# Stacked key rows four apart and one key projection in a cross-attention block

## The chip, the cores and the metric

One Trainium2 chip, all 8 cores. Each core works on two of the 16 batch items and no core talks to another. The metric is the device time, in microseconds, of the slowest core. Lower is better.

## What is computed

A Perceiver block in fp32: cross-attention, then a Mamba-2 mixer with an MLP, then a mixture of experts. The change touches the cross-attention alone, which in the reference is (cut to what matters):

```python
q = layernorm(x) @ Wq.T + bq             # (16, 64, 128) tokens, 16 heads of 8
k = ctx @ Wk.T + bk                      # ctx is (16, 1601, 128)
v = ctx @ Wv.T + bv
p = softmax(q_h @ k_h.T / sqrt(8))       # for each head h, over the 1601 keys
x1 = x + concat_h(p @ v_h) @ Wo.T + bo
```

What follows takes x1 through the mixer (a scan over 64 tokens), the MLP and 8 experts of width 342, of which two count for each token.

## The kernel before, in words

The kernel is one program, with the instructions of each engine written out by hand and semaphores between them. The order of the attention's work on TensorE is a list of steps, `SCRIPT`, made by `script()`. ScalarE and VectorE walk the same list and do their part of each step in that order, so a step that one of them cannot do yet also holds what stands behind it. A core has two batch items and four head groups of four heads each, together eight **slots** (`slot_of`: slots 0 to 3 are item 0, slots 4 to 7 are item 1).

The steps, by their letters:
- `K b c` projects the keys of item b, chunk c of four (401 keys). ScalarE evicts them as bf16 `k_hi` and as fp32 `k_full` (L811), and GpSimd makes the bf16 rest `k_lo` (L404). For slot 0 alone there is a second projection, `g` (L578), with weights laid out so that its result is a finished stack after one ScalarE and one VectorE instruction (L800, L953).
- A key **stack** holds, for one slot, the rows k_hi, k_hi and k_lo of two heads side by side in each half of the partitions, so that one bf16 product of 50 rows gives a product of nearly fp32 quality against query rows hi, lo, hi. The rows are brought there by SyncE's DMAs, `stack(b)` (L342): six of 200 KB for each item, for all four groups at once, each into 16 adjacent partitions (`TERM_AT`). Two more rows of ones at 32 of each half take the shift of the softmax; they are copied in from `ones_rows` (L325). Item 1's keys go into the same `k_hi` and `k_lo`, so ScalarE's `keys(1, c)` waits until the six DMAs of item 0 have landed (`s_stack[0]`).
- `m s u`: max product u of 8 of slot s (L530), half of the heads by 401 keys. VectorE takes the row maximum of each (L1022). `row_max` (L1027) is then split into `shiftT`, by VectorE for slots 0 and 1 (L961, L963) and by GpSimd from slot 2 (L415, L418).
- `t s`: the query with its shift, through a transpose-like product (L536, L538), evicted by ScalarE to `q_sc` (L831).
- `S s r`: scores, keys on the partitions, round r of four (four tiles of 128 keys, the last round one tile of 65) into a pair of the four score banks (L604); ScalarE takes exp of all four tiles in one instruction, to fp32 (L842).
- `v b r`: values of item b, round r, as three bf16 products a tile (L488 to L490) of `ctx_hi`, `ctx_lo`, `wv_hi` and `wv_lo`; GpSimd and ScalarE make these splits (L395, L431, L437, L794).
- `P s r`: weighted sums (L626), fp32: the stationary side is 32 columns of values (four heads of 8, and a column of ones at either side), the moving side the exponentials, in a window of 192 columns and one of 64; four tiles go to four column groups of 32 in one bank. ScalarE copies the sums of a slot to `osum` (L857).
- `f`, `i`, `e`, `h`: products that add the four column groups up and spread the denominators (L548 to L563), with reciprocals of 256 columns on VectorE (L1034, L1038), and `w`: the output projection in four fp32 products (L571), after which L1046 makes x1.
- `D`: products on a tile of ones that only keep TensorE busy (L495).

Steps that write to PSUM, other than K, g, S and P, go round a ring of three banks (`NRING`), so each waits until the third one before it was emptied. Slot s's stream holds S, P and the max products of later slots; these products run about a slot and a half ahead, so those of slot 4, the first of item 1, stand in the middle of slot 2's stream and need the six DMAs of item 1.

All transfers stand on SyncE's queue in one order: x, the early weights, item 0's `ctx` in four chunks, `wkv`, `wq`, item 1's `ctx`, the ones, `stack(0)`, three experts' weights, `mid`, `rows`, `win`, `stack(1)`, and the rest.

## Time and profile before

| | us |
|---|---|
| median of 3 runs | 143.3 (142.92 to 144.09) |
| profiled execution: span of the slowest core (core 1) | 132.1 |
| spans of the other cores | 127.1 to 129.0 |
| profiled execution: around its span, if its own time is taken as the median of the runs | 11.2 |
| busy, core 1: TensorE 114.7, VectorE 79.8, ScalarE 68.1, GpSimd 55.7 | |

The span runs from the first to the last instruction of a core. No device time of the profiled execution itself is given, so the median of the runs stands for it, and the 11.2 us between the two lie before the first instruction and after the last. In the rows, PE is a matmul of TensorE and PEld its weight load, DVE is VectorE, ACT is ScalarE, POOL is GpSimd and SPq is SyncE's queue. An fp32 product is two matmul instructions. L12 is line 12 of the kernel.

### The profile page before, as it was taken

What the parts mean: (1) busy time and instruction counts of PE and PEld (TensorE: products, weight loads), DVE (VectorE), ACT (ScalarE), POOL (GpSimd) and SP (SyncE); (2) the same over time, 40 slices, a digit from 0 to 9 for tenths busy, and PEclk for the clock granted to TensorE, in tenths of its full rate; (3) what the DMA queues carried; (4) which work ended last, traced back from release to release, by engine and by line L of the source; (5) the groups of instructions that cost most, each with busy time, mean ns of one, the idle gap of its engine ahead of it and who ended that gap; (6) DMA issues with size and microseconds to landing.
All of it is one profiled execution on the core that took longest, in us unless ns stands there. A gap on an engine that the chain in (4) does not pass through costs nothing.

```text
span 132.1 us, 3511 instructions; the slowest of 8 cores (127.1 to 132.1 us)
## 1 busy us (share of the span) xinstructions
PE 114.7 (87%) x1319; PEld 78.5 (59%) x1319; DVE 79.8 (60%) x195; ACT 68.1 (52%) x136; POOL 55.7 (42%) x73
## 2 busy tenths in 40 slices
PE   6499995485993799999999998999979889899992
PEld 4254354332242464576766565776869678699992
DVE  6214889913469776544869997085443441598782
ACT  3036993613451156366667688393147418276560
POOL 1450289701439109044090955999247450120000
PEclk9999999955559555558999999999999999999999
DMA  4894009999609999845500032121000000000000
GB/s 69 195 290 146 11 0 154 118 130 315 241 0 145 122 139 296 257 155 165 161 36 5 0 111 62 49 71 40 0 5 0 0 0 0 5 2 0 5 2 20
DMA packets 4872, 11.63 MB, mean 88 GB/s; under 512 B 734, under 2 KB 2150, under 8 KB 4742
## 3 DMA queue, kind: packets, MB, share of 16 engines
q1 hardware_dynamic: 4856, 11.41, 37.5%
q8 instruction: 11, 0.18, 0.6%
q14 instruction: 5, 0.04, 0.1%
HBM read 8.78 MB, written 0.07 MB: 67 GB/s over the span
## 4 chain that ended last, share of the span: by engine, by line
PE 68%; DVE 16%; issue 5%; DMA 4%; POOL 2%; ACT 2%; SPq 1%; DVEq 0%; POOLq 0%
PE ps L626 11%; PE ps L530 10%; PE ps L589 8%; PE ps L604 5%; PE ps L765 4%; PE ps L578 4%; DMA ctx_in<-in_ctx 4%; DVE half_max L1022 3%; DVE q_m L1005 3%; DVE shiftT L963 2%; PE ps L751 2%; PE ps L668 2%; PE ps L757 2%; PE ps L752 2%; POOL pow_out L375 2%
## 5 line engine op out<-in xcount | busy, mean ns | idle before, releaser
L1022 DVE TENSOR_REDUCE half_max<-ps 128x1 f32<-128x401 f32 x64 | 34.4, 571 | 18.4 <-PE ps L530 18.2
L842 ACT ACTIVATE probs<-ps 128x1024 f32<-128x1024 f32 (+1 forms) x32 | 26.8, 867 | 11.9 <-PE ps L604 9.1
L530 PE MATMUL ps<-k_stack,q_m 50*128 50x401 bf16 x64 | 22.0, 404 | 2.4 <-issue 2.0
L626 PE MATMUL ps<-probs,values 128*32 128x192 f32 (+2 forms) x448 | 20.9, 304 | 1.7 <-DVE values L307 1.7
L626 PEld LDWEIGHTS ps<-probs,values 128*32 128x32 f32 (+1 forms) x448 | 12.8, 120 | 10.2 <-issue 6.7
L495 PE MATMUL ps<-spin 128*128 128x256 bf16 x103 | 15.3, 298 | 1.2 <-DVE spin L925 1.2
L604 PE MATMUL ps<-q_sc,k_stack 50*128 50x128 bf16 (+1 forms) x208 | 15.1, 241 | 0.4 <-ACT probs L842 0.3
L404 POOL TENSOR_TENSOR k_lo<-k_full,k_hi 128x401 bf16<-128x401 f32 (+1 forms) x8 | 7.6, 946 | 18.4 <-ACT k_full L811 17.2
L530 PEld LDWEIGHTS ps<-k_stack,q_m 50*128 50x128 bf16 x64 | 5.8, 98 | 14.0 <-DVE half_max L1022 5.8
L495 PEld LDWEIGHTS ps<-spin 128*128 128x128 bf16 x103 | 10.8, 108 | 3.6 <-DVE spin L925 1.2
L426 POOL TENSOR_TENSOR w_lo<-wgu,w_hi 128x684 bf16<-128x684 f32 x8 | 11.9, 1493 | 0.6
L604 PEld LDWEIGHTS ps<-q_sc,k_stack 50*128 50x128 bf16 (+1 forms) x208 | 9.9, 104 | 2.2 <-ACT probs L842 0.7
L914 ACT ACTIVATE gate<-ps,bgu 114x128 f32<-114x128 f32 x24 | 8.1, 367 | 5.5 <-PE ps L757 5.5
L423 POOL TENSOR_TENSOR w_hi<-wgu,one 128x684 bf16<-128x684 f32 x8 | 10.6, 1326 | 0.0
L415 POOL TENSOR_SCALAR shiftT<-row_max 128x2 bf16<-128x2 f32 x6 | 1.4, 225 | 21.7 <-DVE row_max L1027 21.7
L589 PE MATMUL ps<-ctx_in,wkv 128*128 128x401 f32 (+1 forms) x16 | 10.4, 751 | 0.0
L1163 DVE SCALAR_TENSOR_TENSOR hid_e<-ps,bgu,gate 114x128 f32<-114x128 f32 x24 | 8.1, 348 | 1.7 <-ACT gate L914 1.5
L375 POOL TENSOR_TENSOR pow_out<-pow_in,exponents 128x1 f32<-128x1 f32 x6 | 3.3, 554 | 12.5 <-DVE pow_in L941 12.5
L811 ACT ACTIVATE k_hi<-ps,early 128x401 bf16<-128x401 f32 (+1 forms) x8 | 4.8, 598 | 7.0 <-PE ps L589 3.8
L751 PE MATMUL ps<-t_hi,w_hi 128*114 128x128 bf16 x48 | 8.1, 222 | 0.2 <-ACT t_hi L907 0.2
L752 PE MATMUL ps<-t_hi,w_lo 128*114 128x128 bf16 x48 | 7.9, 219 | 0.0
L578 PE MATMUL ps<-ctx_in,early 128*128 128x401 f32 (+1 forms) x8 | 5.4, 827 | 1.9 <-DMA ctx_in<-in_ctx 1.9
(204 smaller groups left out, 210.6 us busy)
## 6 DMA issues: line engine op xcount, KB each, us to landing
wgu<-in_wgu SPq DMA_DIRECT2D x8, 342.0 KB, 8.4
k_stack<-k_hi SPq DMA_DIRECT2D x8, 200.1 KB, 5.9
w<-in_w SPq DMA_DIRECT2D x1, 1368.0 KB
ctx_in<-in_ctx SPq DMA_DIRECT2D x1, 800.5 KB, 7.7
k_stack<-k_lo SPq DMA_DIRECT2D x4, 200.1 KB, 8.9
k_full<-in_cw SPq DMA_DIRECT2D x1, 768.0 KB, 10.0
ctx_in<-in_ctx SPq DMA_DIRECT2D x3, 200.5 KB, 5.8
mid<-in_mid SPq DMA_DIRECT2D x1, 392.0 KB, 10.2
```

Of the source, the lines that this page charges most:

```text
L423: pool.tensor_tensor(w_hi[:, e], wgu[:, e % NSTAGE], one[:].unsqueeze(2).to_broadcast([P, 2, HE]), ALU.mult).then_inc(s_wsp, 1)
L426: pool.tensor_tensor(w_lo[:, e], wgu[:, e % NSTAGE], w_hi[:, e], ALU.subtract).then_inc(s_wsp, 1)
L495: pe.matmul(bank[:, 0:256], spin[:, 0:P], spin[:], start=True, stop=True)
L530: last = pe.matmul(o[:, 0:CH], q_m[rows_, b, g].rearrange("p r q -> p (r q)"), keys_stack(a)[rows_, chunk(c)], start=True, stop=True)
L578: pe.matmul(ps[:, SCORE_BANK + c, 0:ks.stop - ks.start], wk0, ctx_in[:, 0, ks], start=True, stop=True).then_inc(s_gfirst, 1)
L589: pe.matmul(ps[:, SCORE_BANK + c, 0:ks.stop - ks.start], wkv[:, 0, :], ctx_in[:, b, ks], start=True, stop=True).then_inc(s_keys, 1)
L604: last = pe.matmul(ps[0:keys_of(k), SCORE_BANK + 2 * (n % 2) + p, P * (k % 4):P * (k % 4) + P], keys_stack(s)[rows_, k * P:k * P + keys_of ...
L626: last = pe.matmul(ps[32 * group:32 * group + 32, SUMS_BANK, cols], values[0:m, b, k, VW * g + at:VW * g + at + 32], probs[0:m, n % NPROB, ...
L751: pe.matmul(outs[i], his[i], t_hi[:], start=(i == 0), stop=False, skip_group_check=True)
L752: pe.matmul(outs[i], los[i], t_hi[:], start=False, stop=False, skip_group_check=True)
L842: nc.scalar.activation(probs[0:m, n % NPROB, 0:k, :].rearrange("p k (h c) -> p h k c", h=2), ps[0:m, bank:bank + 2, 0:P * k].rearrange("p ...
L1022: dve.tensor_reduce(half_max[:, a % 2, p, c:c + 1], o[:, 0:CH], AX.X, ALU.max).then_inc(s_by_dve, 1)
```

## The change

- Item 0's keys are projected once: step `g` and `k0_stack` go. All keys are evicted as `k_hi` by ScalarE and as `k_lo` by VectorE straight from PSUM; `k_full` and GpSimd's part go.
- A stack now has 64 rows in each half: four **terms** for each key row, at partitions 4n (k_hi), 4n+1 (k_hi), 4n+2 (k_lo) and 4n+3 (ones). The ones are set once by memsets (VectorE for slot 0, GpSimd for the rest). Each DMA writes 32 partitions that stand four apart. Slot 0's stack is brought in two halves of the keys (six DMAs of some 51 KB), slots 1 to 3 one by one (nine of 100 KB), item 1 in three of 400 KB.
- x, the early weights and `wq` with the value weights are loaded by ScalarE's queue; the key weights ride with the first chunk of `ctx`. Item 1's `ctx` is loaded in two parts that stand between the stacks of item 0.
- `K 1 c` are ring steps in slot 0's stream. The max products stand in adjacent pairs (the two halves of one chunk).
- Values are one fp32 product a tile; ScalarE evicts all of them. The splits of `ctx` and of the value weights go.
- Weighted sums go by head pairs: stationary 17 columns (ones and two heads), moving 128 columns, two products a tile, into the column groups by pair and by even or odd tile.
- `f` makes numerators and denominators in 128 columns; `i`, `e` and `h` go; the output projection is one product. GpSimd makes all shifts.

```diff
-SHIFT_AT = 32
-KROWS = 50
+TERMS = 4
...
-VW = GH * HD + 2
+VW = PAIR + 1
...
+    order = [("D", 12, 0), ("K", 0, 0), ("x", 0, 0), ("K", 0, 1), ("q", 0, 0), ("K", 0, 2), ("K", 0, 3), ("q", 0, 1)]
+    order += [("v", 0, 0), ("v", 0, 1), ("D", 4, 0)] + m(2) + [("v", 0, 2)] + m(2) + [("v", 0, 3)]
+    order += m(4) + m(2) + [("D", 6, 0), ("t", 0, 0)] + m(2)
+    extra = {0: [("K", 1, 0), ("K", 1, 1), ("K", 1, 2), ("K", 1, 3)], 1: [("v", 1, 0), ("v", 1, 1), ("v", 1, 2)],
+             2: [("v", 1, 3)], 6: [("f", 0, 0)], 7: [None, None, None, ("f", 1, 0)]}
+    for s in range(SLOTS):
...
+        last = s > 0
+        order += [("S", s, 0)] + more[0] + m(2) + ([("P", s - 1, 2)] if last else [])
+        order += [("S", s, 1)] + more[1] + m(2) + ([("P", s - 1, 3)] if last else [])
+        order += [("S", s, 2)] + more[2] + m(2) + [("P", s, 0)]
+        order += ([("t", s + 1, 0)] if s + 1 < SLOTS else []) + [("S", s, 3)] + more[3] + m(2) + [("P", s, 1)]
+    order += [("P", SLOTS - 1, 2), ("P", SLOTS - 1, 3), ("f", 1, 1), ("D", 3, 0), ("w", 0, 0)]
...
-    return what[0] in "xt" or what[0] == "f" and not what[2] or what[0] == "v" and (what[1] > 0 or what[2] > 1)
+    return what[0] in "xtv"
...
+        k_words = sb("k_words", [P, BC * G * LK // 2])
+        k_stack = k_words[:, :].bitcast(BF16).rearrange("p (b g l) -> p b g l", b=BC, g=G)
...
         probs = sb("probs", [P, NPROB, 4, 2 * P])
...
-            sp.dma_start(x[:], A["x"]).then_inc(s_x, 16)
-            sp.dma_start(early[:], A["early"]).then_inc(s_early, 16)
-            for c in range(NCH):
-                sp.dma_start(ctx_in[:, 0, new_chunk(c)], A["ctx"][:, 0, new_chunk(c)]).then_inc(s_ctx0[c], 16)
-                if c == 0:
...
+            def load_ctx(first, last, signal):
+                sp.dma_start(front[:, first:last], A["ctx"][:, first:last]).then_inc(signal, 16)
+            load_ctx(0, P + CH, s_ctx0[0])
+            load_ctx(P + CH, P + 2 * CH, s_ctx0[1])
+            load_ctx(P + 2 * CH, P + 3 * CH, s_ctx0[2])
+            load_ctx(P + 3 * CH, P + LK, s_ctx0[3])
...
-                for kind, terms in ((k_hi, (0, 1)), (k_lo, (2,))):
+            def first_stack(half):
+                ks = slice(0, 2 * CH) if half == 0 else slice(2 * CH, LK)
...
+                for term, kind in enumerate((k_hi, k_hi, k_lo)):
                     if kind is k_hi:
-                        sp.wait_ge(s_khi, NCH * (b + 1))
+                        sp.wait_ge(s_khi, 2 * half + 2)
                     else:
-                        sp.wait_ge(s_klo, NCH * (b + 1))
-                    for half in HALVES:
-                        for term in terms:
...
+                        sp.wait_ge(s_klo, 2 * half + 2)
+                    sp.dma_start(k_stack[term:P:TERMS, 0, 0, ks], kind[0:P:G, ks]).then_inc(s_first[half], 16)
+            def group_stack(g):
...
+                for term, kind in enumerate((k_hi, k_hi, k_lo)):
+                    sp.dma_start(k_stack[term:P:TERMS, 0, g, :], kind[g:P:G, :]).then_inc(s_stack[g], 16)
+            def batch_stack():
...
+                for term, kind in enumerate((k_hi, k_hi, k_lo)):
+                    if kind is k_hi:
+                        sp.wait_ge(s_khi, 2 * NCH)
+                    else:
+                        emptied(sp, ("K", 1, NCH - 1))
+                    sp.dma_start(k_stack[term:P:TERMS, 1, :, :], kind[:, :]).then_inc(s_stack1, 16)
+            first_stack(0)
+            first_stack(1)
+            group_stack(1)
+            load_ctx(P + LK, P + LK + 2 * CH, s_ctx1[0])
+            group_stack(2)
+            load_ctx(P + LK + 2 * CH, P + 2 * LK, s_ctx1[1])
+            group_stack(3)
...
-            stack(1)
-            sp.dma_start(k_full[:, 0:TAPS * CONV], A["cw"].to_broadcast([P, TAPS * CONV])).then_inc(s_cw, 16)
+            batch_stack()
...
+            ones_stack(0, (LK + 1) // 2)
...
+            ones_stack(1, 0)
...
+            shift(0)
+            shift(1)
+            split_expert(0)
             shift(2)
-            split_expert(0)
+            split_expert(1)
             shift(3)
-            split_expert(1)
+            split_expert(2)
...
-            split_expert(2)
+            split_expert(3)
             shift(6)
-            split_expert(3)
+            split_expert(4)
             shift(7)
...
-                        pe.wait_ge(s_wsplit, 2)
-                        pe.wait_ge(s_ctlo, NCH + 1 if a else min(NCH, (ks.stop - 1) // CH + 1))
-                        last = product3(o[0:n, at:at + P], ctx_hi[:, a, ks], ctx_lo[:, a, ks],
-                                        wv_hi[:], wv_lo[:])
+                        if a:
+                            pe.wait_ge(s_ctx1[0], 16)
...
+                            pe.wait_ge(s_ctx0[min(NCH - 1, (ks.stop - 1) // CH)], 16)
+                        last = pe.matmul(o[0:n, at:at + P], ctx_in[:, a, ks], wv, start=True, stop=True)
+                elif kind == "K":
+                    ks = new_chunk(i)
+                    pe.wait_ge(s_ctx1[i // 2], 16)
+                    last = pe.matmul(o[:, 0:ks.stop - ks.start], wk, ctx_in[:, 1, ks], start=True, stop=True)
...
                     if a == 0:
-                        pe.wait_ge(s_gdone, c + 1)
-                        pe.wait_ge(s_qm0, 2)
+                        pe.wait_ge(s_first[c // 2], 48)
                     else:
-                        pe.wait_ge(s_stack[b], N_STACK)
-                        pe.wait_ge(s_ones, 2 * BC * 16)
-                        pe.wait_ge(s_qm0 if g == 0 else s_qm, 2)
-                    rows_ = slice(64 * p, 64 * p + KROWS)
+                        pe.wait_ge(s_stack1 if b else s_stack[g], 48)
+                    pe.wait_ge(s_qm0 if g == 0 else s_qm, 2)
+                    rows_ = slice(64 * p, 64 * p + 64)
...
-                    groups = range(G) if a == 0 else range(G - 1) if kind == "i" or i else [G - 1]
+                    groups = range(G) if a == 0 else [G - 1] if i else range(G - 1)
...
+                    for what_ in range(2):
+                        for g in groups:
+                            rows_ = slice(32 * g, 32 * g + 32)
+                            for r in range(2):
+                                last = pe.matmul(o[rows_, LQ * what_:LQ * what_ + LQ], sel[:, what_, r, :],
+                                                 osum[:, a, g, LQ * r:LQ * r + LQ], start=(not what_ and not r),
+                                                 stop=True, skip_group_check=True)
                 elif kind == "w":
...
-                                         start=False, stop=(j == GH - 1))
+                    emptied(pe, ("f", 1, 1))
+                    last = pe.matmul(o[:, 0:P], o_n[:], wo, start=False, stop=True)
...
-                    parts = [(j, 4 * r, 0, 2 * (j == GH - 1), slice(LQ * j, LQ * j + LQ)) for j in range(GH)]
-                for group, k, c, at, cols in parts:
-                    m = keys_of(k)
-                    last = pe.matmul(ps[32 * group:32 * group + 32, SUMS_BANK, cols],
-                                     values[0:m, b, k, VW * g + at:VW * g + at + 32], probs[0:m, n % NPROB, c, cols],
...
+                for c, k in enumerate(tiles_of(r)):
+                    for p in range(2):
+                        m, at = keys_of(k), 64 * p + 32 * (k % 2)
+                        first = VW * (2 * g + p)
+                        last = pe.matmul(ps[at:at + VW, SUMS_BANK, 0:P], values[0:m, b, k, first:first + VW],
+                                         probs[0:m, n % NPROB, c, P * p:P * p + P], start=(k < 2),
+                                         stop=(k >= NK - 2), skip_group_check=True)
...
         def _(act):
+            act.dma_start(x[:], A["x"]).then_inc(s_x, 16)
+            act.dma_start(early[:], A["early"]).then_inc(s_early, 16)
+            act.dma_start(wq[:], A["wq"]).then_inc(s_wq, 16)
...
                 if b:
-                    act.wait_ge(s_stack[b - 1], N_STACK)
-                    act.wait_ge(s_klo, NCH * b)
-                for to, signal in ((k_hi, s_khi), (k_full, s_kfull)):
-                    nc.scalar.activation(to[:, ks], ps[:, SCORE_BANK + c, 0:ks.stop - ks.start], ACT.Identity,
-                                         bias=vec(V_BK)).then_inc(signal, 1)
+                    o = filled(act, ("K", b, c))
+                    for g in range(1, G):
+                        act.wait_ge(s_stack[g], 48)
+                    for half in range(2):
+                        act.wait_ge(s_first[half], 48)
+                else:
+                    act.wait_ge(s_keys, c + 1)
+                    o = ps[:, SCORE_BANK + c, :]
+                nc.scalar.activation(k_hi[:, ks], o[:, 0:ks.stop - ks.start], ACT.Identity,
+                                     bias=vec(V_BK)).then_inc(s_khi, 1)
...
+            dve.memset(k_words[:, 0:(LK + 1) // 2], ones_word).then_inc(s_ones0, 1)
...
+                dve.wait_ge(s_khi, NCH * b + c + 1)
+                o = filled(dve, ("K", b, c)) if b else ps[:, SCORE_BANK + c, :]
+                dve.scalar_tensor_tensor(out=k_lo[:, ks], in0=o[:, 0:ks.stop - ks.start], scalar=vec(V_BK),
+                                         in1=k_hi[:, ks], op0=ALU.add,
+                                         op1=ALU.subtract).then_inc(s_by_dve if b else s_klo, 1)
...
+                dve.reciprocal(inverse[rows_, cols], o[rows_, LQ:2 * LQ]).then_inc(s_rden, 1)
+                dve.wait_ge(s_rden, what[1] + what[2] + 1)
+                return dve.tensor_tensor(o_n[rows_, cols], o[rows_, 0:LQ], inverse[rows_, cols], ALU.mult)
```

## Rows read from the trace of the kernel before

**Rows 1.** Spans of the cores, with their mean granted clock.

```profile
core 1: 132.1 us, clock 0.884
core 3: 127.5 us, clock 0.933
```

**Rows 2.** Page, part 2: core 1 in 40 slices of 3.3 us.

```profile
PEclk9999999955559555558999999999999999999999
DMA  4894009999609999845500032121000000000000
```

**Rows 3.** Timeline of core 1 (start, us, engine, line): item 0's stack.

```profile
18.66 2.61 SPq L342 DMA_DIRECT2D k_stack<-k_hi  x4
21.31 1.60 SPq L342 DMA_DIRECT2D k_stack<-k_lo  x2
22.01 0.62 PE L604 MATMUL ps<-q_sc,k_stack 50*128 50x128 bf16 x16
...
31.33 0.60 ACT L811 ACTIVATE k_hi<-ps,early 128x401 bf16<-128x401 f32 x1 [3.15 <-DMA k_stack<-k_lo]
```

**Rows 4.** Timeline of core 3: item 1's stack, and a stall.

```profile
37.00 2.55 SPq L342 DMA_DIRECT2D k_stack<-k_hi  x4
...
50.71 0.42 PE L626 MATMUL ps<-probs,values 128*32 128x64 f32 x2 [4.49 <-issue]
51.07 0.51 PE L530 MATMUL ps<-k_stack,q_m 50*128 50x401 bf16 x1
```

**Rows 5.** DMA view of core 1, 18 to 32 us in 40 slices.

```profile
DMA  0000057999999999999799998999978999999999
GB/s 0 0 0 0 0 165 201 201 165 156 128 146 101 110 110 146 128 101 119 91 146 128 119 110 101 128 184 137 110 101 135 145 111 111 119 156 305 375 391 407
```

**Rows 6.** DMA view of core 1, 0 to 14 us in 40 slices.

```profile
GB/s 0 0 0 0 1 151 111 123 175 221 120 70 97 271 252 230 226 225 240 233 218 272 190 297 337 323 378 338 293 238 293 275 165 101 46 46 37 37 46 27
```

**Rows 7.** Chain that ended last, core 1: start, us, what.

```profile
1.62 4.76 DMA ctx_in<-in_ctx
...
14.78 0.87 PE ps L589 x2
...
32.30 1.64 PE ps L589 x2
...
97.60 2.88 PE ps L668 x24
```

**Rows 8.** Groups of core 1: count | busy us, mean ns | idle before.

```profile
L1022 DVE TENSOR_REDUCE half_max<-ps 128x1 f32<-128x401 f32 x64 | 34.4, 571 | 18.4 <-PE ps L530 18.2
L842 ACT ACTIVATE probs<-ps 128x1024 f32<-128x1024 f32 x24 | 23.9, 1027 | 9.4 <-PE ps L604 9.1
```

**Rows 9.** Timeline of core 1: slot 1's shift and scores, next t.

```profile
40.34 3.13 DVE L963 TENSOR_TENSOR shiftT<-row_max,shiftT 128x2 bf16<-128x2 f32 x1
...
43.61 0.26 PE L536 MATMUL ps<-q_m,ident_bf 128*128 128x128 bf16 x1 [2.77 <-DVE shiftT L963]
...
45.52 0.62 PE L604 MATMUL ps<-q_sc,k_stack 50*128 50x128 bf16 x6
...
51.31 0.29 PE L536 MATMUL ps<-q_m,ident_bf 128*128 128x128 bf16 x1
```

**Rows 10.** Timeline of core 1: two max products together, one alone.

```profile
17.76 0.34 PE L530 MATMUL ps<-k_stack,q_m 50*128 50x401 bf16 x2
...
40.50 0.34 PE L530 MATMUL ps<-k_stack,q_m 50*128 50x401 bf16 x1
```

**Rows 11.** Timeline of core 1: step t of slots 6 and 7, the end.

```profile
77.83 0.22 PE L536 MATMUL ps<-q_m,ident_bf 128*128 128x128 bf16 x1
...
82.53 0.22 PE L536 MATMUL ps<-q_m,ident_bf 128*128 128x128 bf16 x1 [0.53 <-POOL shiftT L418]
...
90.35 0.37 ACT L857 COPY osum<-ps 128x256 f32<-128x256 f32 x1 [0.67 <-PE ps L626]
...
94.27 0.29 DVE L1046 TENSOR_TENSOR x<-ps,xres 128x128 f32<-128x128 f32 x1 [1.31 <-PE ps L571]
```

More of the change, by code:

```diff
@@ L102, in script @@
     return order
 SCRIPT = script()
-RING = [what for what in SCRIPT if what[0] not in "SPKDg"]
+RING = [what for what in SCRIPT if what[0] not in "SPD" and what[:2] != ("K", 0)]
 RING_AT = {what: n for n, what in enumerate(RING)}
@@ L300, in keys_stack @@
             b, g = slot_of(s)
[L301 removed]
+            return k_stack[:, b, g, :]
         def lay_values(copy, o, b, r):
```

364 lines of the change are left out of this document (101 added, 263 removed).

## The prediction

> **What bounds the kernel now.** I read the cores first, then the page's slices, then the chain that ended last, then timelines around its gaps. The cores [rows 1] end between 127.1 and 132.1 us and the slowest, core 1, has a mean clock of 0.884 against 0.933 on core 3; the metric is that of the slowest. The slices [rows 2] show where: TensorE's granted clock on core 1 is 0.5, which is 1.2 instead of 2.4 GHz, for eleven slices, about 27 to 61 us, and the DMA row is full from slice 7 to 10 (20 to 34 us) and again from 13 to 17. Both belong to the key stacks.
>
> Item 0's six stack DMAs are issued at 18.66 to 22.9 us, and ScalarE's next eviction of keys, which waits for the last of them, starts at 31.33 [rows 3]. Before that the engines have little left to do (TensorE is idle for some 3 us) and the clock falls. The first bytes move at about 20.2 us, so 1.2 MB take 11.1 us, 108 GB/s; the DMA view shows 101 to 201, mostly 101 to 146, with the DMA engines full, and 305 to 407 as soon as the experts' weights follow [rows 5]. The queue is thus not short of engines: something in these copies is slow. Item 1's stack repeats it: on core 3 it is issued from 37.0, and slot 4's first max product runs at 51.07, after a hole of 4.49 us [rows 4]. From 62 us on the eight-slot stream is dense: slots 5 and 6 take 82.53 - 77.83 = 4.70 us each [rows 11], with VectorE's eight maxima (34.4 / 64 = 0.54 us each, 4.3 a slot) and ScalarE's exps (1.0 us for four tiles, 4.1 with the rest) close behind TensorE [rows 8]. From the last weighted sum to the end of the span core 1 needs 132.1 - 90.35 = 41.75 us [rows 1, 11], hardly touched by the change.
>
> **The change part by part, on core 1.** I give times at which marks of the stream fall.
>
> *The start.* Before, the first chunk of `ctx` landed at 1.62 + 4.76 = 6.38 us [rows 7] with 471 KB moved. Now x, the early weights and this chunk with the key weights are 473 KB, issued by two engines, but `wq` (256 KB) shares the rings; I take 6.5 (6 to 8). An fp32 projection of 401 keys takes 0.87 us at the full clock and 1.64 at half [rows 7]. Four of them, the first at the low level, with the query products between, end at 12.3; before there were eight. k_hi follows 0.6 us later (L811, 0.60 each [rows 3]), 13.1 with its queue, k_lo on VectorE at 13.7. The stack no longer comes free of DMA for slot 0: its first half leaves at about 11. The second half needs all four k_hi. This added hop and the wait of slot 1's first pair for its own stack (it stands ahead of `t 0`) eat most of what the saved projections give: scores of slot 0 at about 21, against 22.01 [rows 3]. Values as one fp32 product: 0.24 us a tile (2.88 us for 12 products [rows 7]) against three bf16 products at 0.17 us, +0.07 a tile, 2 us over both items, taken below. None of this is on the path as long as item 0's stacks land later still.
>
> *Item 0's stacks.* After 13.1 us SyncE issues twelve stack DMAs and two loads. Its issue costs 0.65 us (2.61 / 4) for a k_hi and 0.80 (1.60 / 2) for a k_lo [rows 3], so 8 x 0.65 + 4 x 0.80 + 2 x 0.43 = 9.3 us, to 22.4; 2 us to land, 24.4. They carry 1.08 MB and 0.82 MB of `ctx`. At the old 108 GB/s, with `ctx` at 270 [rows 6], that is 10.0 + 3.0 us, and with 0.5 and 2 us at the ends the last lands at 28.6. From the other side no rate can beat SyncE's issue. I take 24.4, nearest to the 128-partition rows at 300 and more [rows 5]: rows four apart reach over all 128 partitions, as those loads do, and the old copies wrote 16 neighbours. ScalarE's `K 1 0` waits for this mark as L811 did, 31.3 before: 6.9 us gained, 2.7 in the other case.
>
> The Trainium skill, page "SBUF — State Buffer", section "Door 1: The DMA port swizzle", says that a transfer's rate depends on how many of 16 ports its partitions reach, and gives 104 GB/s for partitions 0 to 15 and 328 for all 128. The trace's 108 GB/s agrees with the first; that strided rows count as all 128 no row here shows. By this rule the copies need 1.08 / 0.328 = 3.3 us (an estimate from the page) and SyncE's issue stays the bound.
>
> *Slot 0's stream after that mark.* `K 1 c` now sits between its pairs. Each step is a projection (0.87 + 0.2), k_hi 0.6 and k_lo 0.63 in a chain, while VectorE has 0.63 + 2 x 0.54: some 2.5 us at the full clock and 3.3 at half, so slot 1's scores start 8.5 to 11.5 us after the mark. Before it was 14.2 us on core 1 (45.52 [rows 9]) with the low clock and with L961 and L963, of which the second took 3.13 us for two columns while GpSimd split item 1's `ctx` [rows 9]; these are gone to an idle GpSimd. I take 10: slot 1 at 34.5, so 11.0 us earlier than 45.5.
>
> *Slots.* Two max products on different halves end in 0.34 us as one alone does [rows 10]. Eight single ones, 401 / 2.4 = 0.167 us each, become four pairs: 0.67 us less TensorE a slot at the full clock, 4.03. VectorE needs 8 x 0.54 + 0.16 = 4.5 by its rows and is late next. I take 4.5 a slot, 0.2 gained (4.1 if VectorE runs without holes; 4.7 if the ring of three splits the pairs). Weighted sums: 16 matmul instructions a round and 256 columns a column group, as before; 17 columns of weights instead of 32 may help, not less than 0 and not more than 0.15 us a round; I take 0 since VectorE is the bound. From slot 1's scores on: slot 1 with 12 fp32 value tiles (2.9) 6.8; slot 2 4.7; slots 3 to 6 18.0; the small VectorE work in slot 5 0.8; `f 0` 0.8; slot 7 without max products 5.0 (90.35 - 82.53 = 7.8 before [rows 11], with the many products of `f` and `i` and reciprocals of 256 columns; now of 64); 2.0 for the low clock after the wait. Sum 38.1, against 90.35 - 45.5 = 44.9. Item 1's stack: its keys are ready at 34, three DMAs behind 1.87 MB of weights (by their shapes) land at about 40, and slot 4's first product is wanted at 34.5 + 9 = 43.5. That hides it; at the old rate it lands at 49.5 and costs 2 us.
>
> *The end.* From the last `osum` (90.35) to x1 (94.27) [rows 11] stood `e`, `h`, `f` and four output products. Now: copy of 128 columns, one group of `f` (0.5), reciprocal and product (0.7), one output product: some 2.0 instead of 3.9 us. 1.9 gained.
>
> Sum: 34.5 + 38.1 + 41.75 - 1.9 = 112.4 us of span, 19.7 less than 132.1. I set the profiled execution's own time equal to the median, 143.3, 11.2 over its span, and keep that: 123.6, say 124.
>
> **The rivals.**
> *The rate stays.* Strided rows are copied no faster. For it: nothing in the trace shows strided rows; each DMA is smaller. Against: the same engines reach 300 and more with all partitions. Price: 4.2 us at item 0, 2 at item 1: 118.6, 129.8 us.
> *The low clock stays.* Waiting for the stacks leaves TensorE idle near 22 to 24 us. On core 1 it then stayed at half clock for over 30 us although busy, on core 3 it came back soon. Slots at half took 51.31 - 43.61 = 7.7 us [rows 9]; less 4 x 0.33 that is 6.4. Slot 0 +1.5, slot 1 with cold values +5.4, slot 2 +2.1, less the 2.0 counted: +7.0, 119.4, 130.6 us. The slowest of eight cores makes this likelier than one core would.
> *Slower than before.* Many small copies on two rows an engine run far slower than big ones; the ones' copies of 25 KB moved 37 to 46 GB/s at the end of [rows 6], though with two rows each. At rate r the span is 96.9 + 2.28 MB / r: both stacks stand on the path. It decides below 65 GB/s; at 55 the span is 138.4, the time 150.
> *The pairs do nothing.* The second of a pair waits for a ring bank, so both run alone. Slots stay at 4.7: +1.2, 125; inside my range.
>
> **How the numbers follow.** Forecast 124, with the last rival inside it: 0.62. Low clock 0.18, rate 0.14, slower 0.05, the rest 0.01 either way. Low end: mark at 23, slot 0 in 8.5, slots at 4.2, no cold slots: 106.5, 118. High end: one rival in full and half of the other, 134. 118 to 134 holds about 0.8. About 1% is what a measurement of this kernel can tell from no change. Faster by over 1%: 0.92; within 1%: 0.03; slower: 0.05.
>
> **What would show it.** In the changed profile: k_stack copies landing at over 200 GB/s, L811's counterpart for item 1 starting at 23 to 26 us; slot 1's scores at 33 to 37; no hole before slot 4's max products; adjacent pairs in 0.34 us; steps `t` 4.2 to 4.6 us apart in slots 4 to 6; GpSimd nearly idle before 25 us; x1 2 us after the last sum. It is wrong if the DMA row stays full at 100 to 140 GB/s, if TensorE's clock is 0.5 over more than eight slices, or if scores of slot 0 start after 25.

## The result and the profile after

After the change the kernel takes 117.47 us (median of 4 runs, 116.55 to 119.05), before it 143.11 (4 runs, 142.59 to 144.09): a ratio of 0.818, 95% interval 0.811 to 0.825 (some executions are in a slower state, with one die at a lower clock, and the ratio leaves them out; the quotient of the two medians is 0.821). I had forecast 124.0 with a range of 118 to 134, so the time fell below the range. The span of the slowest core went from 132.1 [rows 1] to 115.6 us, 16.5 less where I had forecast 19.7 less. The time fell by 25.6. So the span was forecast too low and the time too high, and what failed is what I had put between the two.

The cores of the kernel after, in its profiled execution (own time 117.41, 1.8 over the longest span), answer to [rows 1]:

```profile
core 1: 112.1 us, clock 0.985
...
core 6: 115.6 us, clock 0.926
core 7: 113.6 us, clock 1.000
```

The page of core 6, part 2 in 40 slices of 2.9 us, answers to [rows 2]. The clock falls from 18 to 31 us and once more, for some 3 us, near 52; the other cores have up to three short falls, core 7 none. The DMA engines are nearly full from 17 to 26 and from 35 to 46 us:

```profile
PEclk9999996555599999995899999999999999999999
DMA  3951378893029899363204040000000000000000
```

The timeline of core 6 shows item 0's stack, and answers to [rows 3]:

```profile
3.87 1.18 PE L532 MATMUL ps<-front 128*128 128x401 f32 x2
6.21 0.60 ACT L742 ACTIVATE k_hi<-ps,early 128x401 bf16<-128x401 f32 x1 [2.81 <-DMA early<-in_early]
...
8.07 1.15 SPq L315 DMA_DIRECT2D k_words<-k_hi  x2
...
13.34 0.34 PE L500 MATMUL ps<-k_words,q_m 64*128 64x401 bf16 x2
...
18.46 0.59 SPq L321 DMA_DIRECT2D k_words<-k_lo  x1
...
20.39 0.61 PE L545 MATMUL ps<-q_sc,k_words 64*128 64x128 bf16 x8
...
22.67 0.60 ACT L742 ACTIVATE k_hi<-ps,early 128x401 bf16<-128x401 f32 x1 [0.61 <-PE ps L490]
```

The last copy is issued at 18.46, and ScalarE's first eviction of item 1's keys, my mark, comes at 22.67 instead of 31.33. On this core it waited there for TensorE, since the last copy had landed 3.3 us after its issue, at about 21.8; on cores 0 and 1 it waited for a copy, by some 0.8 us, and started at 22.50 and 22.35. The rate of the copies is best read where they are alone at the head of the queue, at item 1's stack. The DMA view of core 1 from 31 to 36 us in 40 slices answers to [rows 5]; its three copies (1.2 MB) are issued from 30.40 on:

```profile
DMA  0000289999999999999999999999978999134999
GB/s 0 0 0 0 102 333 410 384 384 384 410 410 410 410 384 410 384 410 410 410 436 384 410 384 384 384 359 384 231 154 205 372 344 197 49 98 197 393 393 393
```

Full engines now move some 400 GB/s of copies, where they moved 101 to 146.

The groups of core 6 answer to [rows 8], the slots of core 1 (step t of slots 5 and 6) and the end of core 6 to [rows 11]:

```profile
L937 DVE TENSOR_REDUCE half_max<-ps 128x1 f32<-128x401 f32 x64 | 33.4, 568 | 7.3 <-PE ps L500 6.9
L768 ACT ACTIVATE probs<-ps 128x1024 f32<-128x1024 f32 (+1 forms) x32 | 27.6, 866 | 10.2 <-PE ps L545 9.9
```

```profile
54.47 0.22 PE L506 MATMUL ps<-q_m,ident_bf 128*128 128x128 bf16 x1 [0.46 <-POOL shiftT L396]
...
59.32 0.22 PE L506 MATMUL ps<-q_m,ident_bf 128*128 128x128 bf16 x1 [0.20 <-POOL shiftT L396]
```

```profile
75.04 0.27 ACT L782 COPY osum<-ps 128x128 f32<-128x128 f32 x1 [1.32 <-PE ps L562]
...
77.50 0.29 DVE L948 TENSOR_TENSOR x<-ps,xres 128x128 f32<-128x128 f32 x1 [0.58 <-PE ps L525]
```

The shortest slot takes 59.32 - 54.47 = 4.85 us, more than the 4.70 of before, and x1 follows the last sum by 2.46 us instead of 3.92. From there to the end stand 115.6 - 75.04 = 40.6 us.

### The profile page after: what moved, and what is told of

Its sections match the earlier page's. It is cut to its first block, busy times and chain, and to the rows that moved or that the text cites. A ratio compares the mean times of both kernels' runs of the same rounds, so it can differ in the third digit from the quotient of the medians.

```text
span 115.6 us, 3279 instructions; the slowest of 8 cores (112.1 to 115.6 us)
## 1 busy us (share of the span) xinstructions
PE 99.9 (86%) x1247; PEld 67.9 (59%) x1247; DVE 68.6 (59%) x194; ACT 59.8 (52%) x120; POOL 43.3 (37%) x63
## 4 chain that ended last, share of the span: by engine, by line
PE 59%; DVE 18%; issue 7%; DMA 6%; ACT 5%; POOL 4%; SPq 1%; DVEq 0%; POOLq 0%
PE ps L562 9%; DVE half_max L937 7%; DMA front<-in_ctx 6%; PE ps L490 6%; PE ps L545 5%; PE ps L699 5%; PE ps L500 5%; PE ps L486 5%; PE ps L460 3%; PE ps L602 2%; PE ps L685 2%; PE ps L686 2%; POOL pow_out L369 2%; PE ps L691 2%; DVE k_lo L876 2%
## 5 line engine op out<-in xcount | busy, mean ns | idle before, releaser
L768 ACT ACTIVATE probs<-ps 128x1024 f32<-128x1024 f32 (+1 forms) x32 | 27.6, 866 | 10.2 <-PE ps L545 9.9
L562 PE MATMUL ps<-probs,values 128*17 128x128 f32 (+1 forms) x416 | 19.3, 291 | 1.4 <-ACT osum L782 1.1
L460 PE MATMUL ps<-spin 128*128 128x256 bf16 x93 | 14.0, 301 | 1.8 <-DVE spin L846 1.2
L500 PE MATMUL ps<-k_words,q_m 64*128 64x401 bf16 x64 | 14.8, 366 | 0.9 <-DVE half_max L937 0.4
L562 PEld LDWEIGHTS ps<-probs,values 128*17 128x17 f32 (+1 forms) x416 | 10.2, 101 | 7.3 <-issue 6.7
L545 PE MATMUL ps<-q_sc,k_words 64*128 64x128 bf16 (+1 forms) x208 | 12.7, 238 | 0.0
L403 POOL TENSOR_TENSOR w_lo<-wgu,w_hi 128x684 bf16<-128x684 f32 x8 | 11.9, 1487 | 0.6
L545 PEld LDWEIGHTS ps<-q_sc,k_words 64*128 64x128 bf16 (+1 forms) x208 | 7.2, 102 | 6.6 <-issue 4.9
L400 POOL TENSOR_TENSOR w_hi<-wgu,one 128x684 bf16<-128x684 f32 x8 | 10.6, 1327 | 0.0
L500 PEld LDWEIGHTS ps<-k_words,q_m 64*128 64x128 bf16 x64 | 4.7, 97 | 8.9 <-DVE half_max L937 5.2
L876 DVE SCALAR_TENSOR_TENSOR k_lo<-ps,early,k_hi 128x401 bf16<-128x401 f32 (+1 forms) x8 | 5.1, 637 | 8.0 <-ACT k_hi L742 7.9
L486 PE MATMUL ps<-wq,front 128*128 128x128 f32 (+1 forms) x52 | 7.5, 285 | 0.5 <-ACT values L289 0.3
L369 POOL TENSOR_TENSOR pow_out<-pow_in,exponents 128x1 f32<-128x1 f32 x6 | 3.3, 556 | 10.9 <-DVE pow_in L862 10.9
L490 PE MATMUL ps<-front 128*128 128x401 f32 (+1 forms) x8 | 6.5, 918 | 1.0 <-DVE k_lo L876 1.0
```

The source lines that it names most:

```text
L400: pool.tensor_tensor(w_hi[:, e], wgu[:, e % NSTAGE], one[:].unsqueeze(2).to_broadcast([P, 2, HE]), ALU.mult).then_inc(s_wsp, 1)
L403: pool.tensor_tensor(w_lo[:, e], wgu[:, e % NSTAGE], w_hi[:, e], ALU.subtract).then_inc(s_wsp, 1)
L460: pe.matmul(bank[:, 0:256], spin[:, 0:P], spin[:], start=True, stop=True)
L486: last = pe.matmul(o[0:n, at:at + P], ctx_in[:, a, ks], wv, start=True, stop=True)
L490: last = pe.matmul(o[:, 0:ks.stop - ks.start], wk, ctx_in[:, 1, ks], start=True, stop=True)
L500: last = pe.matmul(o[:, 0:CH], q_m[rows_, b, g].rearrange("p r q -> p (r q)"), keys_stack(a)[rows_, chunk(c)], start=True, stop=True)
```

## The experiments

Times are medians over a kernel's executions, with the lowest and the highest. The kernel before ran again beside each of the five batches of kernels: 141.5, 143.9, 142.8, 144.9 and 144.0 us.

### What stood around the span

**b1_again**, the kernel before, unchanged.

> The kernel before, unchanged. The change took 16.5 us from the span of the profiled executions (132.1 to 115.6) but 25.6 us from the time (143.1 to 117.5). Theory A, the profile shown of before is of a shorter execution than the timed ones: then every execution's time lies 1 to 3 us over the longest span of its cores, as in the kernel after, and the spans of ordinary executions are about 141 us. Theory B, the kernel before pays some 9 us outside its first-to-last instruction: then the spans stay at 127 to 133 us and the time 10 to 12 us above them. My prediction took B's arithmetic for granted.

Measured: 143.73 us (142.64 to 146.46). Theory A holds. In the 35 executions of the kernel before in the five batches, the time lies 1.73 to 1.84 us over the longest span. The spans of the repeated profile:

```profile
core 0: 127.3 us, clock 0.893
core 1: 140.8 us, clock 0.804
...
core 5: 127.7 us, clock 0.933
core 6: 142.4 us, clock 0.808
```

Of their 280 core spans, 63 have a mean clock under 0.85, and they are just the 63 that last over 135 us; 30 of the 35 executions have at least one such core. The other five took 133.6 to 134.1 us, and the trace shown ahead of the prediction [rows 1] is, by its longest span, of an execution of their kind (132.1 + 1.8 = 133.9). Stretches of cores 6 and 5 in the repeated trace (busy us of PE, PEld, DVE, ACT and POOL, then granted clock, DMA share, GB/s):

```profile
core 6: us, PE busy (x) PEld busy (x) DVE busy (x) ACT busy (x) POOL busy (x), PEclk, DMA share, GB/s
44.00:50.00 6.00, 2.52 (x46) 1.53 (x45) 4.18 (x9) 2.36 (x4) 2.92 (x3) 1.00 1.03 168
...
56.00:62.00 6.00, 6.00 (x67) 3.13 (x69) 2.78 (x5) 2.16 (x5) 0.80 (x1) 0.50 0.54 178
86.00:92.00 6.00, 6.00 (x83) 3.73 (x84) 2.37 (x5) 3.76 (x6) 1.85 (x4) 0.50 0.22 58
```

```profile
core 5: us, PE busy (x) PEld busy (x) DVE busy (x) ACT busy (x) POOL busy (x), PEclk, DMA share, GB/s
44.00:50.00 6.00, 2.34 (x45) 1.50 (x45) 3.88 (x8) 2.06 (x4) 2.62 (x2) 0.94 1.02 175
...
56.00:62.00 6.00, 6.00 (x111) 4.01 (x109) 4.17 (x9) 4.01 (x8) 1.24 (x4) 1.00 0.53 178
```

Both cores stand nearly still from 46 to 50 us and both fall to 1.2 GHz. Core 5 is back by 56 us and core 6 only at some 95, though its TensorE, by the modelled ends of its matmuls, has no idle time in between. That costs it 142.4 - 127.7 = 14.7 us, and the metric takes the slowest of eight.

**b4_fill_second, b5_fill_both, b7_fill_first**: idle matmuls in the holes.

```diff
+    at = order.index(("m", G, 0));  order[at:at] = [("D", 40, 0)]    # b4, b5
+    at = order.index(("m", 1, 0));  order[at:at] = [("D", 36, 0)]    # b5, b7
```

> The kernel before with 40 idle matmuls of TensorE (256 columns of ones, 0.11 us each at the full clock) put ahead of slot 4's first max product, where TensorE otherwise stands still for 4 to 5 us while item 1's stack lands. No useful work changes. My theory, that this hole sends the granted clock to 0.5 and that on one or two of eight cores it stays there for some 40 us (51 to 95 us on the slowest core of the repeated kernel, 142.4 against 127.7 us on a core where it came back in 6 us): the second fall disappears or moves, all spans come to 127 to 132 us and the time falls from 143 to 130 to 134 us. Rival, that the clock falls for the load of the slots as such (all engines busy) and the hole is chance: time 143 within 2 us, the clock still 0.5 somewhere between 50 and 95 us.

> As the one with the second hole filled, and 36 more idle matmuls ahead of slot 1's first max product, where TensorE stands still for 3 to 4 us while item 0's stacks land. Theory: neither fall of the clock is left, and slot 1's scores come some 2 us earlier than with the second hole alone filled (slot 0's rest at the full clock): 127 to 131 us. Rival: the first fall has to do with the work ahead of the hole and stays; then the same as with the second hole alone.

> The kernel before with the 36 idle matmuls ahead of slot 1's first max product alone. With both holes' fillings it took 128.8 us, with the second's alone 137.7. By theory I, the 36 also move the boundary of the instruction blocks, so that the second hole shifts 36 matmuls earlier, out of its group, and may be hidden or not; by theory S the second hole stays and the clock falls there. Theory I: 126 to 132 us and no hole at 46 us; theory S: 135 to 144 us.

Measured: 137.69 us (136.69 to 138.78), 128.84 (128.72 to 129.14) and 140.46 (139.79 to 141.46). With both fillings no core has a clock under 0.97, and all 32 spans are 122.4 to 127.4. Work that computes nothing took 15 us off the kernel before. The single fillings missed their numbers. In b4 the 40 matmuls came behind the second hole, not in it (next heading), so the clock fell all the same; but they were run densely, and on six cores the clock came back during them (on cores 3 and 6 it had come back just before):

```profile
52.00:54.00 2.00, 2.00 (x24) 1.47 (x24) 1.31 (x3) 0.87 (x2) 0.06 (x1) 0.50 0.97 317
54.00:56.00 2.00, 2.00 (x16) 1.60 (x14) 0.00 (x0) 1.12 (x2) 1.84 (x4) 0.50 0.37 153
56.00:58.00 2.00, 2.00 (x17) 1.66 (x16) 0.00 (x0) 0.00 (x0) 1.29 (x1) 0.85 0.39 166
```

(b4, core 7; the 40 start at 54.66.) No core of b4 kept the long spell, 0 of 32 under 0.85. In b7, with the first filling alone, there was no such hole (no idle time of TensorE over 1.1 us near 50 us), as its theory I had it, yet 21 of 48 core spans had a clock under 0.85, and in the trace cores 3, 4 and 7 fell at 48 to 50 us and stayed down for some 40 us; the time is that of theory S. So the hole is not needed for the long spell. Why cores 0 and 1 of the same trace did not fall there, and cores 2, 5 and 6 came back within 4 us, no run shows.

### What the second hole is

My prediction read [rows 4] as a wait for item 1's stack. But the row with the 4.49 us is an L626, the 15th and 16th matmul of a group of 16 weighted sums, where nothing waits for a stack. Six cores of that trace have it, of 4.21 to 4.50 us; cores 1 and 7, which had come there later, have none.

**b6_shift8**: `order = [("D", 23, 0), ...` instead of 15.

> The kernel before with 23 instead of 15 idle matmuls at its start, where TensorE waits for the first context chunk anyway. Nothing else moves in time; every later instruction of TensorE stands 8 matmuls further in its stream. Theory I (the second hole is a late block of TensorE's own instructions, a 16 KB packet of the queue named 'instruction' that stands behind the stack copies in full DMA engines): the hole comes 8 matmuls earlier in the work, behind the 6th instead of the 14th matmul of the same group of 16 weighted sums, still 3 to 5 us. Theory S (TensorE waits for item 1's stack, as my prediction read it): the hole stays between the same two matmuls, or stands ahead of slot 4's first max product. The time stays at 141 to 146 us by both.

Measured: the hole has moved by just 8 matmuls, from behind the 14th to behind the 6th, and the one ahead of slot 1's first max product has stayed where it was. The timelines of core 5 in b1 and of core 1 in b6:

```profile
45.71 0.64 PE L626 MATMUL ps<-probs,values 128*32 128x192 f32 x14
50.84 0.42 PE L626 MATMUL ps<-probs,values 128*32 128x64 f32 x2 [4.49 <-issue]
```

```profile
43.85 0.53 PE L626 MATMUL ps<-probs,values 128*32 128x192 f32 x6
46.22 0.62 PE L626 MATMUL ps<-probs,values 128*32 128x192 f32 x10 [1.85 <-issue]
```

So the first hole is a wait for data, as it ends where ScalarE's wait for the stack ends (at 31.34 against 31.33 [rows 3]), and the second is TensorE out of instructions: it keeps its place in the stream of instructions and not in the work. "issue" in a row is only a hint, as the first hole has it too (3.27 us on core 3 of the trace before). b2 (below) agrees: it adds four waits to TensorE's stream, far ahead, and its hole stands two matmuls earlier, behind the 12th (each matmul comes with a weight load, so two matmuls are four instructions). Core 0 of b2:

```profile
50.00 0.42 PE L624 MATMUL ps<-probs,values 128*32 128x64 f32 x4 [4.08 <-issue]
```

In b6 the hole also got shorter, 1.3 to 1.9 us on five cores and none on three, which neither theory had. The time was 134.59 us, and widely spread (129.53 to 143.13): 8 idle matmuls in dead time are worth some 5 us on quiet cores, those with a mean clock over 0.92 (121 to 123 instead of 127). The page's DMA queues have a likely carrier:

```profile
q8 instruction: 11, 0.18, 0.6%
```

Eleven packets of 16 KB, and one of them falls into 47 to 48 us on core 5 of b1, some 3 us before TensorE goes on at 50.84. That TensorE waits for this packet is not shown directly. The Trainium skill, page "Runtime: NRT & Kernel Launch", section "Instruction fetch mechanics", says that an engine's instructions are refilled in blocks of 16 KiB, 256 instructions, over its own DMA queue, at a cost that is mostly hidden. The packets agree with the size; here the cost was not hidden.

**b8_no_copies, b9_two_copies**: item 1's stack copies left out, all or four of six.

```diff
-                for kind, terms in ((k_hi, (0, 1)), (k_lo, (2,))):
+                for kind, terms in ((k_hi, () if b else (0, 1)), (k_lo, () if b else (2,))):     # b8
```

> The kernel before with the rows of ones written by GpSimd (146.5 us as a run of its own) and without item 1's six stack copies, so that slots 4 to 7 score against ones and the output is not the reference's; TensorE's instructions stay in their places. Theory (the instruction block stands behind those copies in the DMA engines): no hole inside the group of weighted sums near 46 us, slot 4 comes 5 us earlier or more, quiet cores end at 120 to 124 us. Rival (the block is late for its own reason, such as when it is asked for): a hole of 3 to 5 us behind the 14th matmul stays.

> The same with two of item 1's six stack copies left (the first term of either half, 400 KB, done by some 42 us), the four others left out, so that slots 4 to 7 score with a part of their terms. Theory: the engines are free of lean copies when the block is asked for, so the hole is gone or under 1.5 us, as without any copy. Rival (the hole is set by position alone): 3 to 5 us behind the 14th matmul.

Measured: 148.56 us (143.39 to 148.87) and 148.95 (147.34 to 149.08). The hole stays behind the 14th matmul, 1.1 to 3.0 us on five cores of either kernel and nothing on three, against 3.2 to 5.0 on three cores of b3, which has all copies. Both theories are half right: where the boundary falls makes the hole, and it is some 2 us shorter without the lean copies. The long spells stayed, and were longer. Taking item 1's copies away does not help the kernel before at all, since its slowest core is slow by the clock.

### The layout of the copies

**a1_adjacent, a7_adjacent_filled**: the kernel after with adjacent rows; a7 also with idle matmuls.

```diff
-  ... k_stack[term:P:TERMS, 1, :, :], kind[:, :]
+  ... k_stack[32 * term:32 * term + 32, 1, :, :], kind[:, :]
```

> The kernel after with one thing undone in its stack copies: each copy of 32 key rows goes to 32 adjacent partitions (0 to 31, 32 to 63, 64 to 95) instead of to every fourth of 128. Same instructions, same bytes, so the scores are of wrong rows and the output is not the reference's. My theory (the reach over partitions sets the rate): the copies of 400 KB take 4 to 6 us to land instead of 3.1 where they alone are in the queue, item 1's first k_hi starts 1 to 4 us later than 22.7 and the time rises by 2 to 5 us. Rival (the copies got faster by being fewer and larger, 32 rows instead of 16): no change within 1 us.

> The stack copies to adjacent partitions once more (127.0 us, 9.5 over the kernel after), now with idle matmuls that hold TensorE's clock: 4 behind each pair of slot 0 and three key projections, 40 ahead of slot 4's first max product. As there, the scores are of wrong rows. It splits the 9.5 us: theory, the slower copies cost some 4 to 5 us as waits (2 at item 0, 3 to 4 at item 1, less what was hidden) and the rest by the clock, so 121 to 124 us. Rival: the copies' waits alone are the cost and the clock adds nothing, 126 to 128.

Measured: 126.98 us (125.11 to 129.20) and 125.92 (125.13 to 128.43). Same bytes, same instructions, 9.5 us more; the median of all core spans goes from 114.0 to 121.0 us. The DMA view (issues: size, median us to landing) of core 1 after and core 5 of a1, and a1's engines from 38 to 46 us:

```profile
k_words<-k_hi SPq DMA_DIRECT2D x2, 400.2 KB, 3.3
...
k_words<-k_lo SPq DMA_DIRECT2D x1, 400.2 KB, 3.7
```

```profile
k_words<-k_hi SPq DMA_DIRECT2D x2, 400.2 KB, 7.1
...
k_words<-k_lo SPq DMA_DIRECT2D x1, 400.2 KB, 10.9
...
DMA packets 326, 0.94 MB, mean 118 GB/s; under 512 B 32, under 2 KB 32, under 8 KB 326
```

The step that I was least sure of holds: rows four apart are copied as fast as loads to all 128 partitions. a7's filling gave nothing clear (the medians differ by 1.1 us and the ranges overlap; by the median of all core spans, 121.2, it gave nothing), so the loss is waiting, as the rival of a7 had it. And the hole for instructions is back. The same group of weighted sums on core 5 of the kernel after and of a1, whose instructions are the same:

```profile
41.51 0.40 PE L562 MATMUL ps<-probs,values 65*17 65x128 f32 x4
```

```profile
47.12 0.28 PE L562 MATMUL ps<-probs,values 65*17 65x128 f32 x1
50.82 0.61 PE L562 MATMUL ps<-probs,values 65*17 65x128 f32 x3 [3.42 <-issue]
```

All eight cores of a1 have it, behind the same matmul, 2.6 to 3.7 us, and no core of the kernel after has it. Here only the rate of the copies differs, so slow copies lengthen the hole, as b8 and b9 showed from the other side, and by its size the hole is about half of the 7 us by which the median core is longer. The rule of the page "SBUF — State Buffer" (the Trainium skill, "Door 1: The DMA port swizzle") agrees in its order; its 189 GB/s for 32 adjacent partitions, a figure for 1 MiB, was not reached by these copies from SBUF to SBUF, which moved 118.

### The parts of the kernel after

**a2_unpaired**: `c, p = divmod(i, 2) if a == 0 else (i % NCH, i // NCH)` on TensorE and VectorE.

> The kernel after with the max products of slots 1 to 7 not paired: all four chunks of one half of the rows first, then of the other, so that neighbours never stand on different row groups. Work and output are the same. My forecast gave the pairs 0.2 us a slot; the profile after shows slots of 4.85 us where the kernel before had 4.70, so by now I expect the pairs give nothing: within 1 us of 117.5. If they do pay as the forecast said (0.67 us of TensorE a slot, of which 0.2 show), 118.5 to 120. If the pairs even cost, because two of three ring banks fill at once and come free late: 115 to 116.5.

Measured: 120.76 us (119.43 to 122.94). The pairs are worth 3.3 us, but mostly not where my forecast had them. Two neighbours on one half end in 0.50 us, on two halves in 0.34, and the shortest slot takes 61.02 - 55.90 = 5.12 us (core 4) against 4.85. Other slots gain less: the six from `t 1` to `t 7` take 37.1 us with pairs (cores 1 and 7 of the kernel after, whose clock stays up there) and 38.0 without (cores 1, 3 and 4 of a2), 0.15 a slot. Most of the rest lies ahead of them: slot 0 takes 10.0 to 11.7 us from t to t instead of 8.4 to 10.6, and between 12 and 66 us the clock is low for 12 us in the median core instead of 7. My later doubt was wrong because it held 4.85 against the 4.70 of a kernel whose slots differ in other ways.

**a6_one_queue**: x, early and wq back on SyncE. **b2_act_loads**: the reverse in the kernel before. **b3_ones_memset**: its ones by memsets.

> The kernel after with x, the early weights and wq loaded again from SyncE's queue, in the order of the kernel before (x and early ahead of the context, wq behind its first item). My forecast said that the two-queue start gives about nothing, the first chunk landing at 6.5 instead of 6.4. The profile after shows the first projection at 3.9, but ScalarE waits for the early weights until 6.2 and scores of slot 0 start at 20.4. Theory: the start is worth less than 1.5 us; time 117 to 119. Rival: it is worth the 2.5 us by which the first chunk came earlier, 119.5 to 120.5.

> The kernel before with x, early and wq loaded from ScalarE's queue instead of SyncE's, as the change does. If the two-queue start is worth something by itself, the first ctx chunk lands some 2 us earlier (4 instead of 6.4 us) and the time falls by 1 to 2 us; if item 0's slow stack copies set the pace whatever comes before, what is gained at the start is still gained at the end, since the keys come earlier too. Theory B (a cost outside the span) would put a drop of several us here if SyncE's queue were the place of it; theory A expects time minus span to stay as in the unchanged kernel.

> The kernel before without the four 25 KB DMAs that write the shift's rows of ones (two partitions each, each of two DMA engines' time); GpSimd writes the stacks full of ones by two memsets instead, some 3 us each, as in the kernel after. If these lean copies hold two of the sixteen DMA engines while item 0's context and stacks wait behind them, the stacks land earlier and the time falls by 2 to 5 us. If they are hidden, within 1 us.

Measured: 120.17 us (118.77 to 120.77), 145.38 (142.59 to 146.17) and 146.50 (141.47 to 148.63). In the kernel after the two queues are worth 2.7 us by the median time and some 1.5 by the median of all core spans: the first projection starts at 3.8 to 4.5 instead of 5.7 to 6.3, but `t 0` comes only 0.8 us earlier. In the kernel before the same edit is no test of this: its first key weights are in the early weights, which then come behind x on ScalarE's queue, and the first projection started at 4.9 to 6.8 us instead of 5.9 to 6.7. Neither this nor the ones made that kernel faster.

**a3_spins, a4_two_keys, a5_two_keys_spins, a8_front, a9_all**: attempts at what is left.

```diff
+    for u in range(0, 2 * NCH, 2):                     # a3, a5, a9
+        at = order.index(("m", 0, u + 1)) + 1;  order[at:at] = [("D", 4, -1)]
-        k_hi = sb("k_hi", [P, LK], BF16)               # a4, a5, a9
+        k_hi = sb("k_hi", [P, BC, LK], BF16)
-                    for g in range(1, G):
-                        act.wait_ge(s_stack[g], 48)
-            act.dma_start(wq[:], A["wq"]).then_inc(s_wq, 16)      # a8, a9: moved behind ctx, on SyncE
```

> The kernel after with 4 idle matmuls behind each pair of slot 0's max products and behind each of item 1's four key projections (32 in all), written to unused columns of the bank of the sums. On the profiled slowest core the clock fell at 18.0 us after TensorE had been 75 to 85% busy, and came back at 31. Theory, that the thin stretch from 12 to 18 us causes the fall: it disappears on most cores, slot 0 goes from 10.6 to about 8.5 us and the time falls by 1 to 3 us. Rival: the clock falls all the same (the load is fp32 or the supply, not idleness), and the spins cost 1 to 2 us.

> The kernel after with k_hi and k_lo of item 1 in buffers of their own (6.4 KB more a partition), so that ScalarE's K 1 0 waits no longer for item 0's twelve stack copies. This wait is the mark of my forecast. Theory: in the kernel after it is not the bound any more on most cores (on the profiled core ScalarE waited there for TensorE, not for a DMA), only on those whose copies land late (2.7 us of wait on one core of the run with spins): the time falls by 0 to 1.5 us. Rival, the forecast's view that the mark sets slot 1's start: a fall of 2 us or more.

> As the one with two key buffers, with 4 idle matmuls behind each pair of slot 0's max products and behind three of item 1's key projections (28 in all). The run with 32 of them held the clock at 1.00 on most cores, yet its time was 119.0, since some cores' copies landed late and ScalarE waited for them. Theory: with that wait gone the clock's gain is seen, slot 0 takes 8.2 us on every core, 114.5 to 116.5 us. Rival: late cores are late for another reason (the start, the other cores' traffic), 117 to 119 as before.

> The kernel after with the 28 columns of per-row constants moved from the early weights into the first context load (they stand ahead of the key weights there), and wq loaded by SyncE behind item 0's context instead of by ScalarE beside it. ScalarE's first k_hi waited 2.8 us for the early weights, until 6.2. Theory: k_hi of chunk 0 at about 5, context chunks some 0.5 us earlier, scores of slot 0 about 1 us earlier; 116 to 117 us. Rival: the start is bound by all its bytes, the same time within 0.7 us.

> The start of the run before this one, together with two key buffers and the 28 idle matmuls (117.0 us without the new start, clock 0.985 to 1.00). Theory: the gains add, 115 to 116.5 us. Rival: the slowest core is slow for its late start alone, which the new order does not mend: 116.5 to 117.5.

Measured: 118.96 us (116.50 to 120.26), 117.76 (116.51 to 118.68), 116.96 (114.90 to 117.55), 118.02 (116.76 to 119.13) and 116.56 (115.68 to 117.58). In a3 the last group of idle matmuls falls between slot 0's weighted sums, in other columns of the same bank, and the sums come out wrong; a5 and a9 leave this group out. The wait at my mark was worth nothing clear by itself (a4), nor was the start (a8). With the idle matmuls the clock is 0.97 to 1.00 in the traces of a5 and a9, slot 0 takes 8.0 us from t to t instead of 8.4 to 10.6, and the median of all core spans goes from 114.0 to 112.7 (a9). But the slowest core is now slow by another cause, a start that is late by up to 3.6 us (`t 0` at 22.45 on core 3 of a9, at 18.86 on core 1), and 116.56 is not to be told from 117.47. No version clearly beats the changed kernel.

## Why the prediction missed

**The failed step: "I set the profiled execution's own time equal to the median, 143.3, 11.2 over its span, and keep that."** Around the span lie 1.8 us, in the kernel before as in the kernel after (b1). The other 9.4 were a difference between executions: the trace was of one of the rare ones in which no core kept the low clock, the median of the others. The change took that difference away (no core of 32 under 0.85 after; 2 of 296 in its nine variants, both in a1), and I had carried it over. With 1.8 in its place my own span gives 114.2, 3.3 too low, and these come from the span's terms. The two errors have opposite signs, so it is luck that 117.5 lies only 0.5 under my range. I also misread [rows 2]: core 1 did not stay at half clock for over 30 us. A slice of 9 stands between the two rows of 5, so it fell twice, for some 13 and 18 us, and I took an execution without a long spell for one that had it.

By medians over executions the longest span fell from 141.1 to 115.7 us, by 25.4, which split so: quiet cores (clock over 0.92) went from 127.5 to 114.0, the median of all cores after, 13.5 us; the slowest core's excess over them from 141.1 - 127.5 = 13.6 to 115.7 - 114.0 = 1.7, 11.9 us. b5 shows that the clock, with the waits under its fillings, holds some 15 us of it. What exactly keeps a core down for 40 us, and why the new order of work is free of it although its clock too falls, up to three times on a core, is open: b8 excludes item 1's copies, b7 the hole.

**The span, 112.4 forecast, 115.7 measured (median of the slowest).**
- *Start*: the first chunk came at 3.9, not 6.5, and scores of slot 0 at 20.4, not 21, since k_hi waited for the early weights until 6.2. I called the two queues nearly free; a6 puts them at 1.5 to 2.7 us.
- *Item 0's stacks*: right, and better than forecast. The mark is at 22.67 against 24.4 (22.4 to 23.8 over the cores). The issues cost what I had summed, 9.8 us against 9.3, and from 12.39 to 19.05 they stand back to back, but they began at 8.07 and not at 13.1, so on six of eight cores the mark waited for TensorE.
- *Slot 0's stream*: 10 us from the mark to slot 1's scores, 32.88 - 22.67 = 10.2 measured, on the slow core; its steps are 3.1 us apart at the low clock, 3.3 forecast.
- *Slots*: the mis-sized term. Slots 3 to 6 were to take 18.0 and 1.6 more for constants and `f 0`, 19.6 in all; core 1 took 65.39 - 43.39 = 22.0 from `t 3` to `t 7`, and cores whose clock fell near 52 us up to 23.2. I took the pairs' gain from 4.70, the slot of the old order, while the shortest of the new one takes 5.12 without pairs and 4.85 with them; `f 0` cost 1.2, not 0.8, and slot 3 took 5.44. In the shortest slot VectorE is busy 4.30 of 4.85 us and t still waits 0.46 for the shift, which suggests, and does not show, that the row maximum's chain sets the pace.
- *Item 1's stack*: hidden, right. But the hole it was to remove was no wait for the stack. It went with the fast copies: with the same instructions and slow copies it is back (a1).
- *End*: 1.46 gained, 1.9 forecast.

**The rivals.** The rate did not stay (the DMA view). The low clock lasted from 18 to 31 us and 3 us near 52 on the worst core, where I had priced it over slots 0 to 2. The pairs did something (a2). Slower copies than 65 GB/s are excluded.

## What to carry to other kernels

Compare the profiled execution's own time with its span before anything is added to it; if the runs of the same program lie 11 us over a span, look at the spans and clocks of all cores in several executions, for the metric may be made by one core's low clock. A wait that a row puts down to "issue" inside a group of matmuls need not be a wait for data: move the instructions by a few and see whether it moves along. Idle matmuls in such places are a cheap probe of what the clock costs, and where rows are copied within SBUF, spread them over all partitions.

## What was not expected of the hardware

- A core's granted clock can stay at 1.2 GHz for 40 us while TensorE, by the modelled ends, has no idle time (core 6 of b1). On six cores of b4 it came back during 40 dense idle matmuls, and no core span of that kernel had a clock under 0.85.
- TensorE ran out of instructions for 4.2 to 4.5 us on six cores of the trace before, and 8 more idle matmuls, long before, made it 1.3 to 1.9 us or nothing (b6). Slow copies within SBUF bring such a hole back, 2.6 to 3.7 us on all cores (a1).
- A copy of 400 KB to rows four apart lands in 3.3 to 3.7 us (core 1 of the kernel after), to 32 adjacent rows in 7.1 to 10.9 (core 5 of a1).
